# Expert stages: every other down projection in three fp32r passes, all down projections three chunks behind

### Which function is being tuned?

```python
def _moe(x, gate_w, w_up, w_down, expert_bias):
    scores = sigmoid(x @ gate_w.T)
    _, sel = top_k(scores + expert_bias, 2)
    top_scores = take_along_axis(scores, sel, axis=-1)
    for e in range(8):
        w_t = sum(where(sel == e, top_scores, 0.0), axis=-1)
        h = square(relu((x * w_t[:, None]) @ w_up[e].T))      # 256 hidden
        acc = acc + h @ w_down[e].T
    return acc

x = x + 0.5 * moe(layernorm(x))
x = x + attention_16_heads(layernorm(x))
x = x + 0.5 * moe(layernorm(x))
x = x + 0.5 * fp4_ffn(layernorm(x))
x = x + causal_attention(layernorm(x))
x = x + 0.5 * fp4_ffn(layernorm(x))
```

### What does the change do?

The weights of the odd chunks' down projection are kept as a high and a low fp32r part. For an odd chunk ScalarE squares twice, once to fp32 and once to fp32r (the high part), GpSimd subtracts the two to give the low part, and TensorE makes three passes: high x high, low weights x high, high weights x low. Even chunks keep the fp32 down projection. All down projections move from two to three chunks behind the up projections, with the steps of a batch's output moved one chunk later. The high and low parts of the squares lie in the buffers `z_hi` and `z_lo`, which the attention stage uses too, so the first odd chunks of the second expert stage wait for attention's last output projections.

```diff
@@ -58,7 +58,9 @@
         ident_bf = sb("ident_bf", [P, P], BF16)
         upT_hi = sb("upT_hi", [P, CH, P], F32R)
         upT_lo = sb("upT_lo", [P, CH, P], F32R)
-        downT = sb("downT", [P, CH, D])
+        downT = sb("downT", [P, CH // 2, D])
+        downT_hi = sb("downT_hi", [P, CH // 2, D], F32R)
+        downT_lo = sb("downT_lo", [P, CH // 2, D], F32R)
         gateT = sb("gateT", [P, 2 * NE], F32R)
         ebias = sb("ebias", [P, NE])
         tri = sb("tri", [P, NE, NE])
@@ -170,7 +172,7 @@
 
 
         kinds = {
-            "moe": "stat dch pch rstd yn yT hi lo logit expl rank wsel wTp wT wst wb0 wb1 wb2 wb3 u t h d acc oT outT",
+            "moe": "stat dch pch rstd yn yT hi lo logit expl rank wsel wTp wT wst wb0 wb1 wb2 wb3 u t h hf hl d acc oT outT",
             "attn0": "dch stat pch rstd yn yT hi lo vp misc pq pk qe ke s max exp inv vs z zh zl o oT outT",
             "ffn": "dch stat pch rstd yn yT xq xf xT g sg u hc0 hc1 hs hq hT hTc o acc pad",
             "attn1": "dch stat pch rstd nch yn yT yc pq qc pk kc pv vc s max exp inv pt ptc o acc",
@@ -200,8 +202,11 @@
             router = [([stage[0:NE, 2 * CH, :]], gateT[:, 0:NE], gateT[:, NE:2 * NE], load["gate"], 16)]
             up = [([stage[:, 4 * g + k, :] for k in range(4)], upT_hi[:, 4 * g:4 * g + 4, :], upT_lo[:, 4 * g:4 * g + 4, :],
                    load["up"], 16) for g in range(CH // 4)]
-            down = [([stage[:, CH + 4 * g + k, :] for k in range(4)], downT[:, 4 * g:4 * g + 4, :], None, load["down"], 16)
-                    for g in range(CH // 4)]
+            down = []
+            for g in range(0, CH // 2, 4):
+                even, odd = ([stage[:, CH + 2 * (g + k) + r, :] for k in range(4)] for r in range(2))
+                down.append((even, downT[:, g:g + 4, :], None, load["down"], 16))
+                down.append((odd, downT_hi[:, g:g + 4, :], downT_lo[:, g:g + 4, :], load["down"], 16))
             qkv = [([stage[:, Q0 + 4 * g + k, :] for k in range(4)], flat_hi[:, g * S:(g + 1) * S], flat_lo[:, g * S:(g + 1) * S],
                     load["qkv"], 48) for g in range(3 * NPR // 4)]
             wo = [([stage[:, O0 + 4 * g + k, :] for k in range(4)], woT_hi[:, 4 * g:4 * g + 4, :], woT_lo[:, 4 * g:4 * g + 4, :], load["wo"], 16)
@@ -732,6 +737,10 @@
                             prep_rank(T, n)
                     if not (g < 2 and first and name != stages[0]):
                         chunk(T, g, first)
+                    if g == 5 and not first:
+                        add_out(T, -1)
+                    if g == CH + 5:
+                        add_out(T, 0)
                     for b, k in prepared(T, g):
                         if k == 5:
                             a_bn(dve, fed(name), b, s["acc"], Turn(0, 2, base).of(1, b + 1))
@@ -749,10 +758,6 @@
                         quantise_vector(dve, (g - 3) // 2)
                     if last and following(name) and following(name)[2] == "attn0":
                         first_vector(dve, s, T, g)
-                    if g == 4 and not first:
-                        add_out(T, -1)
-                    if g == CH + 4:
-                        add_out(T, 0)
                 if last and following(name) and following(name)[2] == "attn0":
                     first_vector(dve, s, T, G)
                 if last:
@@ -776,11 +781,22 @@
             dve.wait_ge(s["acc"], Turn(NPAIR, 2, base).of(1, 0))
             nc.vector.engine_nop().then_inc(done[name], 1)
 
+        def m_rest(pool, s, T, g, first):
+            pool.wait_ge(s["hf"], T.at(CH, g // 2 + 1))
+            pool.wait_ge(s["h"], T.at(G, g + 1))
+            pool.wait_ge(s["d"], T.at(G, before(g - 3, first)))
+            nc.gpsimd.tensor_tensor(z_lo[g // 2 % 2][:, :], hbuf[2][:, :], z_hi[g // 2 % 2][:, :].bitcast(F32), ALU.subtract)\
+                .then_inc(s["hl"], 1)
+
         def moe_gpsimd(pool, name):
             s, base = M[name]
             def body(T, first, last):
                 ln_rstd(pool, s, T, 1)
                 for g in range(G):
+                    if g % 2:
+                        if g in (1, 3) and first and name != stages[0]:
+                            pool.wait_ge(M["attn0"]["o"], NB * NPR)
+                        m_rest(pool, s, T, g, first)
                     for b, k in moe_prepared(name, T, g):
                         if k == 6:
                             a_rstd(pool, fed(name), b)
@@ -790,8 +806,8 @@
                             a_step(pool, fed(name), b, 8)
                     if g == CH - 1 and not last:
                         ln_rstd(pool, s, T, 2)
-                if last:
-                    next_rstd(pool, name, s, T)
+                    if last and g == CH + 2:
+                        next_rstd(pool, name, s, T)
 
             if name == stages[0]:
                 pool.wait_ge(setup["consts"], 2)
@@ -815,8 +831,13 @@
 
         def m_square(act, s, T, g, first):
             act.wait_ge(s["t"], T.at(G, g + 1))
-            act.wait_ge(s["d"], T.at(G, last_use(g, G, first)))
-            nc.scalar.activation(hbuf[g % 3][:, :], tbuf[g % 3][:, :], ACT.Square).then_inc(s["h"], 1)
+            act.wait_ge(s["d"], T.at(G, before(g - 3, first)))
+            if g % 2:
+                act.wait_ge(s["hl"], T.at(CH, before(g // 2, first)))
+                nc.scalar.activation(hbuf[2][:, :], tbuf[g % 3][:, :], ACT.Square).then_inc(s["hf"], 1)
+                nc.scalar.activation(z_hi[g // 2 % 2][:, :], tbuf[g % 3][:, :], ACT.Square).then_inc(s["h"], 1)
+            else:
+                nc.scalar.activation(hbuf[g // 2 % 2][:, :], tbuf[g % 3][:, :], ACT.Square).then_inc(s["h"], 1)
 
         def moe_scalar(act, name):
             s, base = M[name]
@@ -842,6 +863,8 @@
                         if g == o + 10:
                             prep_wT(T, n)
                     if not (g < 2 and first and name != stages[0]):
+                        if g == 3 and first and name != stages[0]:
+                            act.wait_ge(M["attn0"]["o"], NB * NPR)
                         square(T, g, first)
                     for b, k in moe_prepared(name, T, g):
                         if k == 9:
@@ -852,9 +875,9 @@
                             a_step(act, fed(name), b, X_ACT)
                         if k == CH + 5:
                             a_copy(act, fed(name), b, bank[5])
-                    if g == 2 and not first:
+                    if g == 3 and not first:
                         evac(T, -1)
-                    if g == CH + 2:
+                    if g == CH + 3:
                         evac(T, 0)
                     if name == stages[0] and last and g == 3 + 2 * ACT_STEP:
                         act.wait_ge(setup["fq"], ACT_STEP)
@@ -944,8 +967,16 @@
                 pe.wait_ge(s["h"], T.at(G, g + 1))
                 if c == 0:
                     pe.wait_ge(s["oT"], T.at(2, before(n - 1, first)))
-                nc.tensor.matmul(bank[3 + n % 2][:, :], downT[:, c, :], hbuf[g % G % 3][:, :], start=c == 0, stop=c == CH - 1)\
-                    .then_inc(s["d"], 1)
+                o = bank[3 + n % 2][:, :]
+                if c % 2:
+                    pe.wait_ge(s["hl"], T.at(CH, g // 2 + 1))
+                    hi, lo = z_hi[g % G // 2 % 2][:, :], z_lo[g % G // 2 % 2][:, :]
+                    nc.tensor.matmul(o, downT_hi[:, c // 2, :], hi, start=False, stop=False)
+                    nc.tensor.matmul(o, downT_lo[:, c // 2, :], hi, start=False, stop=False)
+                    nc.tensor.matmul(o, downT_hi[:, c // 2, :], lo, start=False, stop=c == CH - 1).then_inc(s["d"], 1)
+                else:
+                    nc.tensor.matmul(o, downT[:, c // 2, :], hbuf[g % G // 2 % 2][:, :], start=c == 0, stop=False)\
+                        .then_inc(s["d"], 1)
 
             def out_transpose(T, n):
                 pe.wait_ge(s["oT"], T.at(2, n + 1))
@@ -970,17 +1001,18 @@
                             a_transpose(pe, fed(name), b, bank[5])
                     if not (g < 3 and first and name != stages[0]):
                         up(T, g, first)
-                    if g >= 2 or not first:
-                        down(T, g - 2, first)
-                    if g == 3 and not first:
+                    if g >= 3 or not first:
+                        down(T, g - 3, first)
+                    if g == 4 and not first:
                         out_transpose(T, -1)
-                    if g == CH + 3:
+                    if g == CH + 4:
                         out_transpose(T, 0)
                     if name == stages[0] and last and g in FP4_AT:
                         weights_tensor(pe, 3, FP4_AT.index(g))
                     if last and following(name) and following(name)[2] == "attn0":
                         first_tensor(pe, s, T, g)
                 if last:
+                    down(T, G - 3, first)
                     down(T, G - 2, first)
                     if following(name) and following(name)[2] == "attn0":
```

(1 more changed line is left out.)

### What does the profiler show before the change?

One profiled execution on the slowest core, in us unless ns is written; L12 is line 12 of the kernel. 1 busy time (PEld: TensorE's weight loads), 2 busy tenths in 40 slices (PEclk: granted clock), 3 DMA queues, 4 the chain that ended last, 5 costly groups with the idle time before them and its releaser, 6 DMA issues.

```text
span 1308.8 us, 20794 instructions
## 1 busy us (share of the span) xinstructions
PE 1216.8 (93%) x5882; PEld 758.6 (58%) x5882; DVE 936.7 (72%) x2678; ACT 704.7 (54%) x1825; POOL 335.0 (26%) x391
## 2 busy tenths in 40 slices
PE   4999999999999999999999997999999788998687
PEld 4566666655555555555555544666666466766466
DVE  4566667577767676767677763777776798578896
ACT  3444444366666666666666663454545443577343
POOL 1000001021112121212121111012211488564776
PEclk9999999999999999999999997999999999999899
DMA  8322222000000000000000001222222000000001
GB/s 232 89 79 76 82 81 82 17 1 1 1 1 2 1 2 2 1 1 1 1 1 1 1 1 52 79 69 87 80 78 77 1 1 1 2 2 1 3 22 41
DMA packets 32521, 44.17 MB, mean 34 GB/s; under 512 B 4056, under 2 KB 14496, under 8 KB 32416
## 3 DMA queue, kind: packets, MB, share of 16 engines
q1 hardware_dynamic: 32416, 42.97, 11.0%
HBM read 40.60 MB, written 2.36 MB: 33 GB/s over the span
## 4 chain that ended last, share of the span: by engine, by line
PE 74%; DVE 9%; POOL 7%; issue 5%; ACT 2%; SPq 2%; DMA 1%; DVEq 0%; POOLq 0%; ACTq 0%
PE bank L947 17%; PE bank L1073 12%; PE bank L1082 9%; PE bank L931 5%; PE bank L932 4%; PE bank L933 4%; PE bank L1056 4%; POOL arena L280 3%; PE bank L1057 2%; PE bank L1058 2%; DVE arena L282 2%; POOL arena L284 2%; POOL bscale L1407 1%; PE bank L1091 1%; PE bank L1093 1%
## 5 line engine op out<-in xcount | busy, mean ns | idle before, releaser
L1302 ACT ACTIVATE arena<-bank,nmax 128x512 f32<-128x512 f32 (+3 forms) x512 | 264.1, 529 | 183.3 <-DVE nmax L1198 183.3
L1198 DVE CUSTOM_DVE_ANT_0 bank<-bank,mask_kq 128x512 f32<-128x512 f32 (+3 forms) x512 | 238.8, 519 | 138.3 <-PE bank L1073 137.9
L819 ACT ACTIVATE hbuf<-tbuf 128x512 f32<-128x512 f32 x256 | 161.0, 631 | 250.2 <-DVE tbuf L695 247.4
L695 DVE SCALAR_TENSOR_TENSOR tbuf<-bank,wb 128x512 f32<-128x512 f32 x256 | 175.3, 691 | 135.4 <-PE bank L933 122.8
L947 PE MATMUL bank<-hbuf,downT 128*128 128x512 f32 x512 | 264.0, 598 | 6.8 <-ACT hbuf L819 6.7
L1073 PE MATMUL bank<-q,k 64*128 64x512 f32 (+3 forms) x1024 | 173.8, 457 | 12.6 <-DVE k L1190 8.6
L931 PE MATMUL bank<-yT_hi,upT_hi 128*128 128x512 f32 x256 | 180.2, 704 | 1.7 <-DVE woT_lo L357 1.7
L1364 POOL TENSOR_TENSOR vscaled<-arena,rinv 128x512 f32<-128x512 f32 x64 | 66.7, 1043 | 430.6 <-DVE rinv L1209 430.6
L1082 PE MATMUL bank<-arena,vscaled 128*64 128x512 f32 (+3 forms) x1024 | 153.8, 443 | 0.3 <-issue 0.3
L1073 PEld LDWEIGHTS bank<-q,k 64*128 64x128 f32 x1024 | 90.9, 186 | 95.1 <-ACT arena L1302 46.8
L1082 PEld LDWEIGHTS bank<-arena,vscaled 128*64 128x64 f32 x1024 | 68.6, 138 | 89.4 <-issue 80.1
(11 more groups left out here) (191 smaller groups left out, 2130.9 us busy)
## 6 DMA issues: line engine op xcount, KB each, us to landing
wb<-w_scratch SPq DMA_DIRECT2D x128, 256.0 KB, 3.2
out_dram<-x_res SPq DMA_DIRECT2D x8, 256.0 KB, 2.3
arena<-in_L_attn_W_qkv_dram SPq DMA_DIRECT2D x3, 512.0 KB, 8.9
arena<-in_L_ffn_w_down_dram SPq DMA_DIRECT2D x1, 1024.0 KB, 7.5
arena<-in_L_attn_W_o_dram SPq DMA_DIRECT2D x1, 512.0 KB, 7.0
x_res<-in_L_attn_x_dram SPq DMA_DIRECT2D x1, 256.0 KB, 2.8
w_scratch<-wT SPq DMA_DIRECT2D x16, 16.0 KB, 1.4
arena<-in_L_ffn_w_down_dram SPq DMA_DIRECT2D x1, 176.0 KB, 3.1
```

Of the source, the lines that this page charges most:

```text
L695: nc.vector.scalar_tensor_tensor(tbuf[g % 3][:, :], bank[g % 3][:, :], 0.0, wb[g // CPE % WBR][:, :], ALU.max, ALU.mult).then_inc(s["t"], 1)
L819: nc.scalar.activation(hbuf[g % 3][:, :], tbuf[g % 3][:, :], ACT.Square).then_inc(s["h"], 1)
L1198: nc.vector.tensor_tensor_reduce(bank[c % 4][:, 0:w], bank[c % 4][:, 0:w], mask_kq[:, 0:w], -1.0, FAR, ALU.add, ALU.min, nmax[g % 2][:, m: ...
L1302: nc.scalar.activation(prob[g % 2][:, h, ROWS[kt]:ROWS[kt + 1]], bank[c % 4][:, 0:S - kt * P], ACT.Exp, scale=-1.0, bias=nmax[g % 2][:, m: ...
```

### How fast was the old version?

| what | value |
|---|---|
| time, median of three runs | 1308.98 us (1308.56 to 1310.14) |
| profiled execution | 1310.69 us, span 1308.8 us |
| TensorE matmul busy | 1216.8 us (93%) |
| VectorE busy | 936.7 us (72%) |
| ScalarE busy | 704.7 us (54%) |
| GpSimd busy | 335.0 us (26%) |
| 60 to 160 us (first expert stage): TensorE, VectorE, ScalarE, GpSimd busy | 100.00, 65.70, 42.56, 5.06 us |
| 860 to 900 us (second expert stage): the same | 39.90, 29.65, 19.26, 7.63 us |

### What happened to the run time?

Change in run time: +4.6%.

The changed kernel takes 1370.61 us (1367.04 to 1372.47) against 1309.2 us for the kernel before, run beside it: 1.0457 times as long, with a 95% interval of 1.0443 to 1.0471. It is slower, and 66 us above the upper end of the forecast range.

A forecast was written before the change was run, and what follows sets the result against it. TensorE was taken to set the pace in the two expert stages. From 1309 us, 22 us of matmul time went off; 4 us of stalls, 2 and 2 us of small terms were added: 1295 us, range 1287 to 1305 us.

The forecast's parts named there:

- The bound: In the two expert stages TensorE sets the pace; the chain of waits holds matmuls alone, 1.55 us per chunk.
- 22 us of matmul time: Expert stages: 128 odd-chunk down projections, each 0.17 us shorter (0.69 instead of 0.86 us), take 22 us off the path.
- some 1 us of slack: Odd chunks: the chain to the low part takes about 3.4 us, the projections standing between about 4.4 us.
- 4 us of small stalls: Odd chunks of the expert stages: small stalls were counted at 4 us in all.
- The strongest other way: Expert batches: low part late once each by 2.2 us of router work, 35 us lost, 1322 us; slower had chance 0.07.
- The small terms: Longer chain at each stage end, 1 us each; attention's shared buffers and splitting of the weights, 1 us each.
- One price: Odd chunks: GpSimd's subtraction was put at about 1.04 us by the nearest row.

### Why was the prediction wrong?

The prediction was 1295 us with a range of 1287 to 1305 us, faster; the kernel takes 1370.6 us against 1309.2 us. The main cause is the new subtraction on GpSimd (the low part of an odd chunk's squares), above all where it meets the batch boundaries: with all subtractions left out the kernel took 1311.6 us, so they cost 59 us of the 61 us lost, and cutting only the two at the boundary, of eight in a batch, gave back 46 us.

**The bound was read rightly, and the removed work was nearly of the forecast size.** TensorE sets the pace, and 22 us of matmul time were to go (128 odd down projections at 0.69 instead of 0.86 us). With the subtraction left out TensorE was busy for 9.2 and 8.7 us less in the two expert stages, 18 us in all.

**The step that failed is that what the change adds is off TensorE, with some 1 us of slack and 4 us of small stalls.** The prediction followed only the chain of the odd chunk itself: multiply, two squares, subtraction, down projection. That chain nearly held: TensorE waited 11 us for low parts, where 4 us of stalls were allowed, and a kernel that did not wait for them at all still took 1369.5 us. What was not followed is the other work of the engine that got the new instruction. GpSimd also makes rstd for the next batch, the reciprocal standard deviation that VectorE needs to normalise the tokens which TensorE then transposes: two tiny operations that take 1.45 us together with their hand-over. Before, GpSimd was idle when the statistics came. Now the subtraction of the last odd chunk stood ahead, and rstd ended 3.1 us behind the statistics instead of 1.7 us. With rstd put ahead of that subtraction the kernel took 1350.8 us: the order in the queue is worth some 20 us.

**The second part is VectorE.** A running subtraction on GpSimd held up VectorE's normalisation. Its four operations took 2.05 us instead of 1.11 us when a subtraction started just ahead of them. With only that one subtraction of a batch cut to a column they took 1.12 us, and the kernel 1351.1 us. With both subtractions at the boundary cut, two of eight in a batch, it took 1324.8 us, 46 us less than the changed kernel. The Trainium skill says this in SBUF — State Buffer, section "Who interferes with whom": VectorE operations in a two-port mode contend with GpSimd for a shared pair of ports; whoever issues first has it for the whole instruction, and the other blocks. The trace agrees, though it does not show the mode: the first normalising operation, started 0.07 us behind a subtraction, lasts until that ends (1.28 us), and the other three take 0.8 us together; in the second stage VectorE is busy 174.07 us after and 154.42 us before with the same 393 instructions. The other six subtractions of a batch cost 20 us more in the two expert stages (487.0 us with the two cut, 466.9 us with none left); how much of that is late low parts and how much VectorE held up inside the batch no run separates.

**What the lateness cost was raised by the clock.** TensorE idled 1.7 to 3.5 us at twelve boundaries. Behind seven of these waits the granted clock fell towards the lower of its two levels (1.2 of 2.4 GHz), to 0.58 and 0.56 in the two stretches of 2 us after one of 2.0 us, and an fp32 down projection took 1.91 instead of 1.02 us. Against the kernel without the subtraction, TensorE was idle 13.7 and 23.9 us longer in the two stages and busy 7.2 and 18.1 us longer with as many instructions: 38 us of waiting and 25 us of longer matmul time. The granted clock was 0.97 and 0.92 in these stages against 0.98 in both; by an estimate from these clocks (what is missing to 1.00, times the length of the stage) some 20 of the 25 us are the clock's. The forecast priced neither.

**The gain itself was not free either.** The sum took 22 us off the path as if nothing else was close to it. Without the subtraction the time was still 1311.6 us, the same as before within 0.2%. Of the gain 6.0 us came in the first expert stage and was spent again by 5.4 us in attention, which the edit does not touch (see below). In the second stage TensorE came to the transposes of the next batch earlier, while statistics, rstd and normalisation came no earlier; it waited 1.0 to 1.3 us for them at five boundaries, and that stage took 220.7 us against 220.9 us. With the subtraction left out and the transposes moved one chunk later, the time fell to 1297.6 us and the second stage to 214.1 us; some 4 of these 14 us came from shorter waits at the starts of the stages, not from the boundaries. A slack that is hidden before the change, because no wait is recorded, can be near zero.

**The strongest other way named the right size of delay in the wrong place.** It had 2.2 us lost once per batch, by router work that makes a low part late, for 1322 us. A delay of 1.7 to 3.5 us once per batch did come, but through the normalised batch, and the lower clock behind it was not counted.

**The small terms.** Longer ends of the stages, shared buffers and the split of the weights were to cost 4 us together, a figure for which the forecast had no rows; attention and everything behind the second expert stage are 3.8 us longer in the changed kernel, but no run took these terms apart.

**One price was low.** GpSimd's subtraction takes 1.30 us; 1.04 us was read from a multiplication whose second input is a broadcast and whose output is fp32, not fp32r; which of these makes the difference no run shows. The Trainium skill, GPSIMD Engine Reference, section "4.1 Engine selection", names GpSimd about twice as slow as VectorE for elementwise operations of two inputs. The trace agrees, 1.30 us against 0.68 us for VectorE's subtraction of the same size, one of whose inputs lies in PSUM.

What stays open: the three kernels in which TensorE had no wait for the low part in its expert loop (low part not awaited, no subtraction, no subtraction with later transposes) spent 4.6 to 5.5 us more in attention than the kernel before, with two idle times of 2.1 to 2.5 us for which the trace names no releaser. In the same three the trace has 21 packets of one instruction queue between 300 and 700 us, in the others 12. Whether the two belong together no run tested. It hides part of what those kernels gained in the expert stages.

### What carries over to other kernels?

Before giving an idle engine a new bulk instruction, list the small instructions that it already issues, and ask of each who waits for it and how long it may now stand behind the bulk one; a low busy share (here 26%) tells nothing of that. Put large GpSimd operations where VectorE has no operation on SBUF tensors that somebody waits for. When the pace-setting engine is made faster, check every hand-over with a fixed place in its program: the producers stay as slow as they were, so move the consumer along with it.

### What did the runs show of the hardware that was not expected?

A VectorE operation of 0.17 us on 32 columns can take 1.26 us when it meets a GpSimd subtraction. In the second stage before it is the first line; the other two, from the second stage after, show it beside GpSimd's subtraction:

```profile
882.47 0.17 DVE L277 TENSOR_SCALAR xscale<-xmax 128x32 f32<-128x32 f32 x1
...
875.30 1.29 POOL L788 TENSOR_TENSOR z_lo<-hbuf,z_hi 128x512 fp32r<-128x512 f32 x1 [1.97 <-ACT hbuf L837]
875.36 1.26 DVE L282 TENSOR_SCALAR xscale<-xmax 128x32 f32<-128x32 f32 x1
```

Both end at about 876.6 us. A reduction (L689, 0.42 us at 104.76 us) ran inside a subtraction of 104.61 to 105.89 us with its usual length, so not every operation is held. As to the clock, idle times of nearly the same length had different sequels: behind a wait of 1.74 us, at 64.95 us, the granted clock stayed at 1.00, and behind one of 2.01 us, at 121.66 us, it fell to 0.58. Length alone does not decide it: in the kernel in which TensorE did not wait for the low part, it fell to 0.58 over the 4 us behind a wait of 1.94 us, at 92.68 us, and stayed at 1.00 behind one of 2.00 us, at 122.30 us.
